# Early-fusion kernel: the second pair's recurrence and experts, and the second group's coordinates and first transform, are moved to earlier windows of the first rounds

**Trace summary.** One profiled execution on the slowest core, in us unless ns is written; L12 is line 12 of the kernel. 1 busy time (PEld: TensorE's weight loads), 2 busy tenths in 40 slices (PEclk: granted clock), 3 DMA queues, 4 the chain that ended last, 5 costly groups with the idle time before them and its releaser, 6 DMA issues.

```text
span 8501.0 us, 116814 instructions
## 1 busy us (share of the span) xinstructions
PE 6019.9 (71%) x32464; PEld 4511.9 (53%) x32464; DVE 4947.9 (58%) x16210; ACT 3298.6 (39%) x9891; POOL 5944.1 (70%) x6159
## 2 busy tenths in 40 slices
PE   7777778787878878787877879687886875243212
PEld 6546546665665746666565647566465653122112
DVE  2247575847475665848475674847566573746422
ACT  2123434444443444344434444344443443233322
POOL 0027667777777777777777777777777777777775
PEclk7766666566656676666666666666766675555555
DMA  1102222222222222222222222222222222222221
GB/s 21 27 19 67 59 52 58 61 61 59 63 60 62 61 56 61 61 60 60 63 60 60 61 57 61 58 62 60 62 59 58 59 59 53 51 53 52 52 53 41
DMA packets 660635, 471.82 MB, mean 56 GB/s; under 512 B 560624, under 2 KB 561008, under 8 KB 659632
## 3 DMA queue, kind: packets, MB, share of 16 engines
q0 software_dynamic: 196608, 403.05, 18.5%
q1 hardware_dynamic: 462086, 60.65, 4.5%
q10 hardware_dynamic: 1258, 0.22, 0.0%
HBM read 461.32 MB, written 2.10 MB: 55 GB/s over the span
## 4 chain that ended last, share of the span: by engine, by line
POOL 62%; issue 21%; PE 10%; DVE 4%; DMA 1%; DVEq 1%; SPq 1%; ACT 1%; POOLq 0%; ACTq 0%
POOL GATH L750 62%; PE MM L486 1%; PE MM L438 1%; DVE KV L985 1%; PE MM L501 1%; DMA SW<-in_sw 1%; SPq L373 1%; PE MM L522 1%; PE MM L525 1%; PE MM L461 0%; PE PB L1318 0%; PE PB L1349 0%; PE PB L1382 0%; PE PB L1370 0%; PE TP L495 0%
## 5 line engine op out<-in xcount | busy, mean ns | idle before, releaser
L750 POOL DMA_INDIRECT GATH<-in_table,IDX x6144 | 5937.9, 966 | 2506.2 <-issue 2442.7
L978 ACT ACTIVATE GATH<-GATH,WT 128x128 f32<-128x128 f32 x6144 | 1883.9, 390 | 1913.8 <-DMA GATH<-in_table,IDX 1913.6
L985 DVE TENSOR_REDUCE KV<-GATH 128x128 f32<-128x2048 f32 x384 | 1391.9, 3625 | 1142.1 <-ACT GATH L978 1131.1
L486 PE MATMUL MM<-SPEC,SW 32*32 32x8 f32 (+1 forms) x11200 | 1044.8, 257 | 136.5 <-DMA SW<-in_sw 70.4
L486 PEld LDWEIGHTS MM<-SPEC,SW 32*32 32x32 f32 (+1 forms) x11200 | 1033.5, 213 | 178.2 <-issue 174.5
L621 DVE COPY TURN<-TP 80x512 f32<-80x512 f32 (+1 forms) x512 | 345.2, 684 | 431.8 <-PE TP L518 268.8
L1485 PE MATMUL PB<-AREA 128*64 128x64 f32 (+1 forms) x2304 | 318.5, 299 | 390.9 <-ACT AREA L1260 390.9
L438 PE MATMUL MM<-F,TURN 128*128 128x80 f32 x2048 | 371.1, 341 | 198.5 <-DVE TURN L621 185.1
L1485 PEld LDWEIGHTS PB<-AREA 128*64 128x64 f32 (+1 forms) x2304 | 255.9, 192 | 472.7 <-issue 424.4
L438 PEld LDWEIGHTS MM<-F,TURN 128*128 128x128 f32 x2048 | 342.1, 253 | 251.9 <-issue 199.2
L572 ACT ACTIVATE U<-MM 128x320 f32<-128x320 f32 (+1 forms) x416 | 218.6, 526 | 645.1 <-PE MM L438 380.8
(11 more groups left out here) (229 smaller groups left out, 10073.8 us busy)
## 6 DMA issues: line engine op xcount, KB each, us to landing
GATH<-in_table,IDX POOLq DMA_INDIRECT x6144
SW<-in_sw SPq DMA_DIRECT2D x1280, 40.0 KB
CONV<-in_cwb SPq DMA_DIRECT2D x128, 4.0 KB
CONV<-in_cwb SPq DMA_DIRECT2D x128, 0.1 KB
U<-in_xT SPq DMA_DIRECT2D x16, 96.0 KB
out<-OUTB SPq DMA_DIRECT2D x16, 96.0 KB, 1.9
W1E<-in_w SPq DMA_DIRECT2D x1, 512.0 KB
W2E<-in_w SPq DMA_DIRECT2D x1, 512.0 KB
```

Of the source, the lines that this page charges most:

```text
L486: m = e.matmul(pv[r, :, k, :], SW[r, half, k % HM, w:w + WID * beside], Sv[r, :, c * MODES + k, :], start=True, stop=True)
L750: e.indirect_dma_start(GATH[:, r, k, :], None, table, bass.IndirectOffsetOnAxis(IDX[:, u // H, u % H, k:k + 1], 0)).then_inc(gath[r], 16)
L978: m = e.activation(GATH[:, r, k, :], GATH[:, r, k, :], ACT.Copy, scale=WT[:, u // H, u % H, k:k + 1])
L985: e.tensor_reduce(KV[:, u // H, :, u % H, :], GATH[:, u % RING, :, :].rearrange("p k (c d) -> p c d k", c=2), AX.X, ALU.add).then_inc(S["g ...
```

**Timings so far.**

- time, median of 3 runs: 8509.3 us (8507.53 to 8516.29)
- profiled execution, its own time: 8502.9 us
- span of the profile: 8501.0 us
- PE busy: 6019.9 us (71%)
- DVE busy: 4947.9 us (58%)
- ACT busy: 3298.6 us (39%)
- POOL busy: 5944.1 us (70%)
- gathers, line 750: 6144, mean 966 ns, 5937.9 us busy
- chain of waits that ended last: POOL 62%, issue 21%, PE 10%, DVE 4%

**Task.**

```python
h = tok_ref(x, ...)                      # 4 x gelu(irfft2(rfft2(x) modes . sw) + 1x1 conv), then two dense layers
h = concatenate([h, txt], axis=1)        # (32, 192, 64)
h = h + attn0(layernorm(h))              # recurrence of tanh over the sequence axis given to it
h = h + ffn0(layernorm(h))               # 8 experts with capacity, top 1
h = h + attn1(layernorm(h))              # 8 heads, shared keys and values
h = h + ffn1(layernorm(h))               # product keys:
    # scores, idx = top_k(sim, 16) for both key halves; final_indices = the best 16 of their sums, per head
    # k = sum(kv_scores * keys_table[ind]); v = sum(kv_scores * values_table[ind]); causal attention; @ Wo
```

**Modification.**

`first_rounds` gets another order. In `alone`: `coords` of the second group moves from the second window into the first, beside the first pair's front and behind `tokens_b`; the whole of `forward0` (before: the first 8 of its 13 steps) stands in the second window, beside the first third of the search, and `keep_x` with it; the third window gets a chain with the second pair's `rnn` and `moe` (`next_rnn`, `next_moe`). In `beside`: the front has only `att` and `pk` left. The first pair's 24 units are consumed as 10 in `alone`, 9 and 5 in the two windows of `beside` (before: 8, 8, 8). In the first search ScalarE's exponential stands a little later in the order.

```diff
-    alone = [[whole("rnn", "moe", "att", "pk"), whole("tokens_b")],
-             [[("top", 0, TOP_STEPS)], whole("coords") + [("forward0", 0, ROWQ)]],
-             [[("top", TOP_STEPS, len(STEPS["top"]))], [("forward0", ROWQ, F_T)] + whole(*LAYER_0[1:], *LAYER_1), whole("hold", "ahead")],
-             [whole("keep_x")]]
-    beside = [[whole("rnn", "moe", "att", "pk"), whole(*LAYER_0), [("rows", H, 2 * H)]],
-              [whole("top"), whole(*LAYER_1, "tokens"), [("rows", 2 * H, NT3 * H)]],
+    alone = [[whole("rnn", "moe", "att", "pk"), whole("tokens_b", "coords")],
+             [[("top", 0, TOP_STEPS)], [("forward0", 0, F_T)], whole("keep_x")],
+             [[("top", TOP_STEPS, len(STEPS["top"]))], whole(*LAYER_0[1:], *LAYER_1), whole("next_rnn", "next_moe"), whole("hold", "ahead")]]
+    beside = [[whole("att", "pk"), whole(*LAYER_0), [("rows", AHEAD, EARLY_ROWS)]],
+              [whole("top"), whole(*LAYER_1, "tokens"), [("rows", EARLY_ROWS, NT3 * H)]],
               [whole("keep_x")]]
...
+AHEAD, EARLY_ROWS = 10, 19
...
-                yield TOP_STEPS * t + 6.3
+                yield TOP_STEPS * t + (8.5 if t == 0 and isinstance(j, int) and j == 0 else 6.3)
...
-            return H if isinstance(i, int) and i == 0 else 0
+            return AHEAD if isinstance(i, int) and i == 0 else 0
...
+"next_rnn": lambda: t_rnn(e, j + 1), "next_moe": lambda: t_moe(e, j + 1),
...
-                    "rows": units(v_consume, e, i, first_unit(i), NT3 * H), "ahead": units(v_consume, e, j, 0, H)}
+                    "rows": units(v_consume, e, i, first_unit(i), NT3 * H), "ahead": units(v_consume, e, j, 0, AHEAD)}
```

More of the change, by code:

```diff
@@ L157 @@
          "top": [3, 3, 3, 3, 4, 4, 4, 4, 4, 4, 2] * NT3,
-         "back": [3.5] * 3 + [2.6] * 4 + [2.2] * 3 + [7] * 7 + [4], "last": [3.5] * 2 + [2.6] * 4 + [2.2] * 2 + [7] * 4 + [3.5, 2.2] + [7] * 4 + [4], "keep_x": [2], "rows": [1] * NT3 * H, "ahead": [1] * H, "hold": [1]}
+         "back": [3.5] * 3 + [2.6] * 4 + [2.2] * 3 + [7] * 7 + [4], "last": [3.5] * 2 + [2.6] * 4 + [2.2] * 2 + [7] * 4 + [3.5, 2.2] + [7] * 4 + [4], "keep_x": [2], "rows": [1] * NT3 * H, "ahead": [1] * 10, "hold": [1]}
 STEPS.update({s + "1": STEPS[s + "0"] for s in ("forward", "mix", "inverse")})
+STEPS.update({"next_" + s: STEPS[s] for s in ("rnn", "moe")})
 BACK_IN = 3
@@ L1596, in first_unit @@
         def first_unit(i):
-            return H if isinstance(i, int) and i == 0 else 0
+            return AHEAD if isinstance(i, int) and i == 0 else 0
         def QUEUE(e, k, i, j, g, l):
             return {"coords": lambda: sp_coords(e, g), "forward0": lambda: sp_forward(e, g, l), "forward1": lambda: sp_forward(e, g, l + 1), "mix0": lambda: sp_mix(e, g, l), "mix1": lambda: sp_mix(e, g, l + 1),
-                    "tokens": lambda: sp_tokens(e, g), "tokens_a": lambda: sp_half_tokens(e, 0), "tokens_b": lambda: sp_half_tokens(e, 1), "rnn": lambda: sp_front(e, j, g), "back": lambda: sp_back(e, k), "last": lambda: sp_last(e, i)}
+                    "tokens": lambda: sp_tokens(e, g), "tokens_a": lambda: sp_half_tokens(e, 0), "tokens_b": lambda: sp_half_tokens(e, 1), "rnn": lambda: sp_front(e, j, g), "next_rnn": lambda: sp_front(e, j + 1, g), "back": lambda: sp_back(e, k), "last": lambda: sp_last(e, i)}
         def TENSOR(e, k, i, j, g, l):
@@ L1605, in TENSOR @@
                     "mix0": lambda: t_mix(e, g, l), "mix1": lambda: t_mix(e, g, l + 1), "inverse0": lambda: t_inverse(e, g, l, 0), "inverse1": lambda: t_inverse(e, g, l + 1, 0),
-                    "tokens": lambda: t_tokens(e, g), "tokens_a": lambda: t_half_tokens(e, 0), "tokens_b": lambda: t_half_tokens(e, 1), "rnn": lambda: t_rnn(e, j), "moe": lambda: t_moe(e, j), "att": lambda: t_att(e, j),
+                    "tokens": lambda: t_tokens(e, g), "tokens_a": lambda: t_half_tokens(e, 0), "tokens_b": lambda: t_half_tokens(e, 1), "rnn": lambda: t_rnn(e, j), "moe": lambda: t_moe(e, j), "next_rnn": lambda: t_rnn(e, j + 1), "next_moe": lambda: t_moe(e, j + 1), "att": lambda: t_att(e, j),
                     "pk": lambda: t_pk(e, j), "back": lambda: t_back(e, k), "last": lambda: t_last(e, i)}
@@ L1611, in SCALAR @@
                     "mix0": lambda: a_mix(e, g, l), "mix1": lambda: a_mix(e, g, l + 1), "inverse0": lambda: a_inverse(e, g, l, 0), "inverse1": lambda: a_inverse(e, g, l + 1, 0),
-                    "tokens": lambda: a_tokens(e, g), "tokens_a": lambda: a_half_tokens(e, 0), "tokens_b": lambda: a_half_tokens(e, 1), "rnn": lambda: a_rnn(e, j), "moe": lambda: a_moe(e, j), "att": lambda: a_att(e, j),
+                    "tokens": lambda: a_tokens(e, g), "tokens_a": lambda: a_half_tokens(e, 0), "tokens_b": lambda: a_half_tokens(e, 1), "rnn": lambda: a_rnn(e, j), "moe": lambda: a_moe(e, j), "next_rnn": lambda: a_rnn(e, j + 1), "next_moe": lambda: a_moe(e, j + 1), "att": lambda: a_att(e, j),
                     "pk": lambda: a_pk(e, j), "top": lambda: a_top(e, j), "back": lambda: a_back(e, k), "last": lambda: a_last(e, i),
-                    "rows": units(a_consume, e, i, first_unit(i), NT3 * H), "ahead": units(a_consume, e, j, 0, H)}
+                    "rows": units(a_consume, e, i, first_unit(i), NT3 * H), "ahead": units(a_consume, e, j, 0, AHEAD)}
         def VECTOR(e, k, i, j, g, l):
@@ L1618, in VECTOR @@
                     "inverse0": lambda: v_inverse(e, g, l, 0), "inverse1": lambda: v_inverse(e, g, l + 1, 0),
-                    "tokens": lambda: v_tokens(e, g), "tokens_a": lambda: v_half_tokens(e, 0), "tokens_b": lambda: v_half_tokens(e, 1), "rnn": lambda: v_rnn(e, j), "moe": lambda: v_moe(e, j), "att": lambda: v_att(e, j),
+                    "tokens": lambda: v_tokens(e, g), "tokens_a": lambda: v_half_tokens(e, 0), "tokens_b": lambda: v_half_tokens(e, 1), "rnn": lambda: v_rnn(e, j), "moe": lambda: v_moe(e, j), "next_rnn": lambda: v_rnn(e, j + 1), "next_moe": lambda: v_moe(e, j + 1), "att": lambda: v_att(e, j),
                     "pk": lambda: v_pk(e, j), "top": lambda: v_top(e, j), "back": lambda: v_back(e, k), "last": lambda: v_last(e, i), "keep_x": lambda: v_keep_x(e, j, not isinstance(i, int) or i >= 0, not isinstance(i, int) or i < PAIRS - 1),
-                    "rows": units(v_consume, e, i, first_unit(i), NT3 * H), "ahead": units(v_consume, e, j, 0, H)}
+                    "rows": units(v_consume, e, i, first_unit(i), NT3 * H), "ahead": units(v_consume, e, j, 0, AHEAD)}
         @block.sync
```

**Estimate beforehand.** GpSimd's 6144 gathers were taken to bound the kernel, its last ring release setting the total. Terms 40 + 11 - 15 - 2 gave 34 us less: 8475 us, range 8447 to 8506.

**Outcome.** Run time stayed within half a per cent, down by 0.18%.

The changed kernel takes 8492.6 us (median) where the kernel before takes 8508.4 us in the same comparison: 15.8 us less, ratio 0.9982 with a 95% interval of 0.9976 to 0.9989.

A forecast was written before the change was run, and what follows sets the result against it.

The forecast's parts named there:

- the path: GpSimd's gathers bound the kernel; after its last long ring wait, ending at 1210.35 us, it runs freely to the end.
- four terms: First rounds: 40 us off the middle stretch, 11 off the search stretch, 15 added to the first, 2 for the coordinates.
- The time follows GpSimd's last release from its ring: GpSimd waits 63.5 us for ring slots; the total moves with the last release until the waits are used up.
- the rival that feared a later first gather: Coordinates and first transform delay the first gather, recurrence stalls shared engines; last release 20 us later, 8530 us; slower 0.12.
- The recurrence and experts beside the first search: Moved from the full TensorE stretch into the slack one: middle stretch shrinks by 40 us, first grows by perhaps 15.
- The coordinates beside the first front: Placing the second group's coordinates beside the first pair's front costs some 2 us.
- The split 10, 9, 5: Second search's stretch consumes five units instead of eight, three reductions of about 3.6 us fewer: 11 us less.

**Why the prediction had the path right and three of its four terms wrong.**

The main cause of the measured 15.8 us: the changed kernel's two moves, of the recurrence with the experts and of the coordinates with the first transform, gain time, and the new split of the first pair's units takes part of it back. With the split alone put back to 8, 8, 8 the kernel took 8477.8 us where the kernel before took 8512.2, 34.4 us less (ratio 0.9955, 0.9941 to 0.9968); the full change has 0.9982 (0.9976 to 0.9989), and the two intervals do not touch. What the split costs on top of the two moves is 18.6 us as the difference of the two gains, 14.8 as that of the two medians (8492.6 and 8477.8), and 9.0 by the moment of GpSimd's last long wait in the two traces.

**The time follows GpSimd's last release from its ring: right.** The prediction said that GpSimd runs freely from the last long wait on, so that the total moves with the moment when that wait ends. Before, it ends at 1210.35 us of a span of 8501.0, after at 1198.05 of 8489.0. Over all eight combinations of the parts this moment ranged from 1189.0 to 1225.5 us, and the rest of the span stayed between 7287.1 and 7293.1 us. The start of the gathers does not count while GpSimd still waits for slots later: after, the first gather came 7.6 us later (588.42 against 580.84), and the waits for the ring shrank by 19.7 us. So the rival that feared a later first gather had the later start, but not the later release.

**The recurrence and experts beside the first search: near in size, but not by filling idle time.** The prediction took 40 us from the second front's stretch and gave 15 to the stretch ahead, which had idle time to fill: 25 us net. With this move alone the stretches changed by -41.4 and +22.3 us, 19.1 net, and the time by 20.8 us (8484.8 against 8505.5). The 40 was met and the 15 too small. TensorE's idle time in the stretch ahead, which was to take in the work, fell by 1.4 us only (51.2 to 49.8); in the second front's stretch it fell by 5.9 (21.7 to 15.8). The other 11.8 of the 19.1 us stand in no term of the prediction: TensorE was busy 292.7 us in place of 304.5 with the matmuls of the two stretches (3610 and 3611 of them). Its mean granted clock rose from 0.62 to 0.71 of full speed in the stretch ahead and fell from 0.70 to 0.66 in the other. Why the new order got this clock was not tested.

**The coordinates beside the first front: wrong sign.** The prediction charged 2 us and saw no gain. With the coordinates and the first transform moved alone, the kernel took 8489.3 us against 8512.2. The first front is a chain of waits with TensorE busy 119.6 of 162.6 us; with 11 us more work for it the same front lasted 163.0 us. That made room for the whole transform beside the first third of the search, and the stretch behind lost its last 5 steps: 186.6 to 164.9 us. The gain overlaps with that of the recurrence, which then adds 33.4 us to this shorter stretch (164.9 to 198.3) where it added 22.3 to the longer one. By the last long wait in the traces the coordinates alone gain 20.9 us, the recurrence alone 16.7 and both together 21.3, not the sum. The medians give 23.0, 20.8 and 34.4; the intervals of the coordinates alone (0.9959 to 0.9983) and of both moves (0.9941 to 0.9968) overlap, so these runs do not settle what the recurrence adds to the coordinates.

**The split 10, 9, 5: wrong sign, and the step on which the sum failed.** The prediction counted three reductions fewer beside the second search, 11 us, as a plain gain. That stretch did become shorter, by 9.9 us against the kernel with both moves and 8, 8, 8. But the three units went into the two stretches ahead, which grew by 10.9 and 8.6 us, and the prediction charged nothing for that.

In the second of them ScalarE comes to rows that are not there and waits. GpSimd, which issues 16 gathers of 966 ns and some 0.3 us between them, needs about 20 us for a unit. By 987 us, the end of the second front, the changed kernel has asked for 19 units, and GpSimd has gathered 19; with 8, 8, 8 it has asked for 16 by 968 us, and GpSimd has gathered 18. The last gather of the 19th unit after, and of the 18th with 8, 8, 8:

```profile
974.68 0.95 POOL L753 DMA_INDIRECT GATH<-in_table,IDX  x1 [0.30 <-issue]
...
961.28 0.94 POOL L753 DMA_INDIRECT GATH<-in_table,IDX  x1 [0.30 <-issue]
```

The timeline of ScalarE in the changed kernel shows the waits:

```profile
917.05 1.28 ACT L981 ACTIVATE GATH<-GATH,WT 128x128 f32<-128x128 f32 x4 [3.00 <-DMA GATH<-in_table,IDX]
...
957.27 3.03 ACT L981 ACTIVATE GATH<-GATH,WT 128x128 f32<-128x128 f32 x10 [3.58 <-DMA GATH<-in_table,IDX]
...
977.21 2.44 ACT L981 ACTIVATE GATH<-GATH,WT 128x128 f32<-128x128 f32 x8 [1.28 <-DMA GATH<-in_table,IDX]
```

The bracket is the idle time ahead of the multiplication and what ended it: the landing of a gather. Everything behind it in ScalarE's program, among it the emptying of TensorE's banks for the layer and the front, waits along. The three add to 7.9 us in a stretch that is 8.6 us longer than with 8, 8, 8. All four kernels with the split 10, 9, 5 have such waits between 560 and 1000 us, 14.1 to 66.8 us; none of the four with 8, 8, 8 has one. The split alone made the kernel before 10.0 us slower (8515.5 against 8505.5, ratio 1.0013, 1.0004 to 1.0022), with 38.8 us of these waits; added to the coordinates alone it cost 37.5 us (from -23.0 to +14.5), with 66.8. Added to the recurrence alone it cost 2.5 us, which these runs do not tell from nothing.

The first of the two stretches has no such wait in the changed kernel, and its growth is not explained. Two more units stand in it (6.7 us of VectorE and 10.1 of ScalarE), but added to the recurrence alone the same two units left it as it was (208.9 and 208.3 us). Nor are the waits the whole account: of the 19.5 us by which the two stretches grew, 9.6 are busy time of TensorE (287.0 to 296.5 us) for nearly as many matmuls (3433 and 3426), at a mean granted clock lower by 0.01 in each.

The Trainium skill, "PSUM — Partial Sum Buffer", section "Engine vs sequencer instructions", says that the queues of ScalarE, VectorE and GpSimd are strictly first in, first out. The traces here agree: ScalarE did nothing else in the 3.00, 3.58 and 1.28 us ahead of the three multiplications above.

The prediction's sum was 25 for the recurrence, 11 for the split and 2 lost to the coordinates, 34 us. By the medians it was 34.4 for the two moves together and 18.6 lost to the split: 15.8 us. That the two moves alone bring just the predicted total is chance, since it holds a gain where the prediction had a loss, and none from the split. That the time lay in the predicted range owes something to these errors of opposite sign.

What stays open: what of the coordinates' gain is due to the coordinates, the last 5 steps of the transform, the copy of the inputs or the exponential, which were moved together; why TensorE's clock rose with the recurrence moved; and how the split's cost on top of both moves comes about in the first of the two stretches. A split between the two was not tried.

**What to carry to other kernels.**

Moving a consumer earlier in an in-order engine's program helps only as far as its producer can deliver. Count, up to the end of each window, the units asked for and those that the producer can have made since its start: here 19 and 19 by 987 us with waits, 16 and 18 by 968 us without. The pace within a window does not decide by itself: with both moves and 8, 8, 8 eight units stood in 150.8 us, one per 18.9 us, without a wait, and with the split alone nine in 208.9 us, one per 23.2, with 27.8 us of waits, as GpSimd had no unit in hand when that window began (10 asked for, 10 gathered). Charge work that leaves one stretch to the stretch that takes it in; idle time of an engine in a stretch of interleaved chains need not be free room (51 us before, 50 with the recurrence and experts put there), while in a serial chain it can be (11 us taken in for 0.4). When a change has several parts, run the parts: here a change that gained 15.8 us held two moves that gained 34.4 together and a split that took 18.6 of it.

**What the runs showed of the hardware that was not expected.**

The same matmuls kept TensorE busy for different times by where they stood: with the recurrence and experts moved alone, 292.7 us in place of 304.5 for the two stretches, at a mean granted clock of 0.71 and 0.66 in place of 0.62 and 0.70.

The engines' order ahead of the first expert matmul of the first pair is the same in the four kernels with the coordinates moved, yet that matmul started at 424.0 us with the coordinates alone, 424.2 with the split beside them, 426.6 in the whole change and 427.3 with both moves. Moments in single traces of different programs therefore compare to some 3 us here, and a difference of that size between two last releases, such as 1189.4 and 1189.0, says nothing by itself.
